# A four-layer graph kernel: the seam slot reordered, the last normalisation moved to a middle slot

**Trace summary.** The page is one execution under the profiler, slowest core; times in us unless marked ns, Lnnn a source line. Parts: engine busy times, 40 slices in busy tenths (PEclk is TensorE's granted clock), DMA queues, the critical chain, the costliest instruction groups (busy, mean ns, idle before and its releaser), DMA issues.

```text
span 2133.6 us, 34670 instructions
## 1 busy us (share of the span) xinstructions
PE 2043.6 (96%) x13500; PEld 1840.6 (86%) x13500; DVE 1609.4 (75%) x4339; ACT 1061.7 (50%) x1965; POOL 131.9 (6%) x198
## 2 busy tenths in 40 slices
PE   7899999999999999999999999999999999999997
PEld 6788888988888888888988888898888888888896
DVE  6477868778687787878777786877868787787875
ACT  5445536455453645546454553645545364453643
POOL 0000000000000000000100000000000000000000
PEclk9999999999999999999999999999999999999998
DMA  4100000000000000000000000000000000000000
GB/s 139 50 11 11 21 21 11 21 21 21 11 21 21 11 21 11 21 20 11 31 11 20 11 21 21 11 21 21 21 11 21 21 11 20 11 21 20 11 11 20
DMA packets 23652, 44.70 MB, mean 21 GB/s; under 512 B 2624, under 2 KB 2880, under 8 KB 23488
## 3 DMA queue, kind: packets, MB, share of 16 engines
q1 hardware_dynamic: 23488, 42.48, 5.7%
HBM read 25.70 MB, written 16.78 MB: 20 GB/s over the span
## 4 chain that ended last, share of the span: by engine, by line
PE 90%; ACT 4%; DVE 4%; issue 2%; DMA 0%; SPq 0%; POOL 0%; POOLq 0%; ACTq 0%; DVEq 0%
PE psum L494 11%; PE psum L479 11%; PE psum L332 10%; PE psum L419 6%; PE psum L340 6%; PE psum L468 6%; PE psum L519 5%; PE psum L525 5%; PE psum L520 5%; PE psum L469 5%; PE psum L336 5%; PE psum L423 3%; PE psum L506 3%; PE psum L575 2%; ACT xs L693 1%
## 5 line engine op out<-in xcount | busy, mean ns | idle before, releaser
L966 DVE TENSOR_TENSOR zs<-psum,zs 128x512 fp32r<-128x512 f32 (+1 forms) x456 | 262.9, 609 | 191.9 <-ACT zs L693 191.8
L693 ACT ACTIVATE zs<-psum 128x512 fp32r<-128x512 f32 (+1 forms) x456 | 235.8, 535 | 196.7 <-PE psum L479 164.5
L494 PE MATMUL psum<-xs,zs 128*128 128x256 f32 x2048 | 270.8, 285 | 0.0
L494 PEld LDWEIGHTS psum<-xs,zs 128*128 128x128 f32 x2048 | 258.1, 191 | 5.0
L693 ACT ACTIVATE full<-psum 128x512 f32<-128x512 f32 x160 | 94.8, 593 | 284.1 <-PE psum L494 146.5
L340 PE MATMUL psum<-ident,full 128*128 128x128 f32 x1220 | 172.3, 274 | 11.8 <-DMA full<-in_L_gnn_wk_dram 5.1
L419 PE MATMUL psum<-vs,zs 128*128 128x512 f32 x512 | 141.2, 397 | 26.0 <-ACT vs L693 26.0
L340 PEld LDWEIGHTS psum<-ident,full 128*128 128x128 f32 x1220 | 140.0, 141 | 28.5 <-issue 8.2
L693 ACT ACTIVATE vs<-psum 128x512 fp32r<-128x512 f32 x128 | 76.6, 598 | 131.7 <-PE psum L525 131.7
L332 PE MATMUL psum<-vs,zs 128*128 128x512 f32 x512 | 140.2, 396 | 0.7 <-ACT zs L693 0.7
L419 PEld LDWEIGHTS psum<-vs,zs 128*128 128x128 f32 x512 | 91.7, 188 | 54.2 <-DVE full L1225 36.1
(11 more groups left out here) (198 smaller groups left out, 5153.6 us busy)
## 6 DMA issues: line engine op xcount, KB each, us to landing
full<-in_x_dram SPq DMA_DIRECT2D x32, 512.0 KB, 3.5
out_dram<-full SPq DMA_DIRECT2D x32, 512.0 KB, 2.7
full<-in_L_gnn_W_lang_dram SPq DMA_DIRECT2D x2, 1024.0 KB, 5.4
full<-in_L_gnn_W_grav_dram SPq DMA_DIRECT2D x2, 1024.0 KB, 8.1
full<-in_L_gnn_W_O_dram SPq DMA_DIRECT2D x2, 1024.0 KB, 5.4
full<-in_L_gnn_W_V_dram SPq DMA_DIRECT2D x2, 1024.0 KB, 5.0
full<-in_adj_dram SPq DMA_DIRECT2D x1, 256.0 KB, 2.6
full<-in_L_gnn_bias_dram SPq DMA_DIRECT2D x1, 256.0 KB, 6.9
```

What stands on the lines that cost most here:

```text
L494: last = mm(halves(bank)[:, n, :], y[:, e, n * P:(n + 1) * P], HTH[s][:, e, :], start=(y is ZH[s][kind] and e == 0 and n == 0), stop=(y is ...
L693: return nc.scalar.activation(dst, src, func, **kw)
L966: return tt(dst, src, plain(hi), ALU.subtract)
```

**Old kernel.**

| what | before |
|---|---|
| time, median of 3 runs | 2135.47 us (2132.74 to 2135.55) |
| profiled execution | 2135.43 us, its span 2133.6 us |
| PE busy | 2043.6 us, 96% of the span |
| DVE busy | 1609.4 us, 75% |
| ACT busy | 1061.7 us, 50% |
| mean granted TensorE clock | 0.995 |
| x loads and stores | 32 each of 512 KB, 3.5 and 2.7 us to landing |

**Reference program.**

```python
# x: (32, 256, 512), adj: (256, 256)
x = _layernorm(x + L0(x, wq, wk, adj, bm))     # layer 0: attention over the 512 columns
x = _layernorm(x + L1(x, adj, ...))            # layer 1: two kernels, cosine and Gauss
x = _layernorm(x + einsum('bnf,nm->bmf', x, adj * adj) + bias)   # layer 2
x = _layernorm(x + L3(x, adj, ...))            # layer 3: as layer 1

def L0(x, wq, wk, wm, bm):
    scores = (wq . x)[:, None, :] + (wk . x)[:, :, None]      # (b, 512, 512)
    att = softmax(leaky_relu(scores), axis=-1)
    return relu(einsum('oc,bcm->bom', wm, einsum('bcn,bmn->bcm', x, att)) + bm)

def L1(h, mask, W_lang, W_grav, W_V, W_O, gate, log_sigma):
    z_l, z_g, v = h @ W_lang.T, h @ W_grav.T, h @ W_V.T
    A_l = relu(cosine(z_l, z_l)) without its diagonal
    A_g = exp(-dist2(z_g, z_g) / (2 sigma^2)) without its diagonal
    K = w * rownorm(A_l * mask) + (1 - w) * rownorm(A_g * mask)
    return (K @ v) @ W_O.T
```

**Patch.** The wait of `adj_x` for the row step moves from the front of the product to the third tile, and the tile order becomes 1, 2, 0, 3; tile 2 gets a wait of its own for the value split, which on DVE moves from the end of the slot before to behind `split_x`. On PE `k_rows` goes behind the projections of kind 1, part (0, 1), with `transpose_k` right behind it; `mix_values` goes ahead of part (2, 3) of these projections; the Gram product of kind 0 is cut in two, half of it ahead of each pair of attention tiles. ACT and DVE follow this order; ACT's x + bias (`shift_x`) goes behind the first Gram copy. The last normalisation (statistics on DVE, power on GpSimd, two operations on ACT) leaves the seam and is done in the next turn's middle slot of the same r, with buffers of its own; for that, layer 1's residual is written to X and no longer to CUR, the load of the next x waits until layer 2's split has read X (`x2l_ready`), the store waits for the moved normalisation, and the wait for the store moves from `add_kv` to the normalisation of layer 2.

```diff
-TILE_ORDER = (2, 1, 0, 3)
+TILE_ORDER = (1, 2, 0, 3)
...
             def store(s, j):
-                sp.wait_ge(cur0_ready[s], j * 3 + 3)
-                sp.wait_ge(cur1_ready[s], j * 3 + 3)
+                sp.wait_ge(last_ready[s], j * 2 + 2)
...
-                    sp.wait_ge(res_ready[s], i * 6 + 4)
+                    sp.wait_ge(x2l_ready[s], i * 2 + 2)
                     load(s, i + 1)
...
                 pe.wait_ge(xh_ready[s], j * 2 + 2)
-                pe.wait_ge(cos_ready[s], j * 2)
                 for t in TILE_ORDER:
                     cols = slice(t * P, (t + 1) * P)
                     if t == 1:
                         pe.wait_ge(gauss_ready[s], j * 4)
+                    if t == 2:
+                        pe.wait_ge(vl_ready[s], j * 4)
+                    if t == 0:
+                        pe.wait_ge(cos_ready[s], j * 2)
...
                 project_lo(s, js, l, 0, (0, 1))
                 project_lo(s, js, l, 0, (2, 3))
+                project_hi(s, js, l, 1, (0, 1))
                 if jn is not None:
                     k_rows(r, jn)
-                project_hi(s, js, l, 1, (0, 1))
+                if jr is not None:
+                    transpose_k(r, jr, 1, jn)
                 project_lo(s, js, l, 1, (0, 1))
                 if jr is not None:
-                    transpose_k(r, jr, 1, jn)
+                    mix_values(r, jr, 1, jn)
                 project_hi(s, js, l, 1, (2, 3))
                 project_lo(s, js, l, 1, (2, 3))
-                if jr is not None:
-                    mix_values(r, jr, 1, jn)
+                gram(s, js, l, 0, (0,))
                 if jn is not None:
                     aggregate(r, jn, (0, 1), jr)
-                gram(s, js, l, 0)
+                gram(s, js, l, 0, (1,))
...
+            def last_normalise(s, j):
+                act.wait_ge(last_shift_ready[s], j + 1)
+                for n in range(NT):
+                    run(CUR[s][:, n, :], CUR[s][:, n, :], ACT.Identity, scale=last_rstd[s][:, n:n + 1],
+                        bias=last_shift[s][:, n:n + 1]).then_inc(last_ready[s], 1)
...
                 split_kt(r, jr, 0)
+                if jr:
+                    last_normalise(r, jr - 1)
                 split_z(s, js, l, 1, 1)
...
+            def last_stats_var(s, j):
+
+                for n in range(NT):
+                    dve.wait_ge(res_ready[s], j * 6 + (4 + n + 1))
+                    own_later(s, nc.vector.bn_stats(last_stats[s][:, n, :], CUR[s][:, n, :]))
+                own_wait(s)
+                for n in range(NT):
+                    own_later(s, nc.vector.bn_aggr(last_mv[s][:, n, :], last_stats[s][:, n, :]))
+                own_wait(s)
+                ts(last_veps[s][:], last_mv[s][:, :, 1], EPS_LN, None, ALU.add).then_inc(last_var_ready[s], 1)
...
                 split_z(s, js, l, 0, 1)
+                if jr:
+                    last_stats_var(r, jr - 1)
                 split_z(s, js, l, 1, 0)
                 split_kt(r, jr, 0)
+                if jr:
+                    last_norm_shift(r, jr - 1)
                 split_z(s, js, l, 1, 1)
...
                 split_v(s, js, l, 0)
                 split_xt(r, jr, 1)
-                if s == 0:
-                    split_v(s, js, l, 1)
...
                 if jn is not None:
                     split_x(r, jn)
                 if jr is not None:
+                    split_v(r, jr, 1, 1)
                     kernel_rows(r, jr, 1)
                     kernel_mix(r, jr, 1)
```

More of the change, by code:

```diff
@@ L105, in gnn_stack @@
         rstd = [sbuf(f"rstd{s}", [P, NT]) for s in range(2)]
+        last_stats = [sbuf(f"last_stats{s}", [P, NT, 6]) for s in range(2)]
+        last_mv = [sbuf(f"last_mv{s}", [P, NT, 2]) for s in range(2)]
+        last_veps = [sbuf(f"last_veps{s}", [P, NT]) for s in range(2)]
         last_rstd = [sbuf(f"last_rstd{s}", [P, NT]) for s in range(2)]
@@ L781, in normalise @@
             def normalise(s, j, layer):
-                k = (0, None, 1, 2)[layer]
-                act.wait_ge(shift_ready[s], j * 3 + (k + 1))
-                scale, bias = (last_rstd, last_shift) if layer == 3 else (rstd, shift)
-                for n in ((0, 1) if layer == 3 else (1,)):
-                    src = psum[s][:, 2 + n, :] if layer == 2 else (CUR if layer else X)[s][:, n, :]
-                    run((CUR if layer else X)[s][:, n, :], src, ACT.Identity, scale=scale[s][:, n:n + 1],
-                        bias=bias[s][:, n:n + 1]).then_inc((cur0_ready, cur1_ready)[n][s], 1)
+                act.wait_ge(shift_ready[s], j * 2 + (layer // 2 + 1))
+                if layer == 2:
+                    act.wait_ge(stored[s], j * 16)
+                src, dst = (psum[s][:, 3, :], CUR[s][:, 1, :]) if layer == 2 else (X[s][:, 1, :], X[s][:, 1, :])
+                run(dst, src, ACT.Identity, scale=rstd[s][:, 1:2], bias=shift[s][:, 1:2]).then_inc(cur1_ready[s], 1)
+            def last_normalise(s, j):
[3 more added lines that the diff above has]
+                        bias=last_shift[s][:, n:n + 1]).then_inc(last_ready[s], 1)
             def split_xt(s, j, l):
@@ L905, in seam_slot @@
                 split_z(s, js, l, 0, 1)
+                if jr is not None:
+                    split_kt(r, jr, 1)
                 if jn is not None:
@@ L1042, in norm_stats @@
                     else:
[L1043 to L1045 removed]
+                        dve.wait_ge(res_ready[s], j * 6 + (layer * 2 + n + 1))
+                        src = X[s][:, n, :]
+                    own_later(s, nc.vector.bn_stats(stats[s][:, n, :], src))
             def norm_var(s, j, layer):
+                own_wait(s)
@@ L1058, in norm_shift @@
-                scale, bias = (last_rstd, last_shift) if layer == 3 else (rstd, shift)
-                stt(bias[s][:], mv[s][:, :, 0], -1.0, scale[s][:], ALU.mult, ALU.mult).then_inc(shift_ready[s], 1)
+                dve.wait_ge(rstd_ready[s], j * 3 + (layer + 1))
+                stt(shift[s][:], mv[s][:, :, 0], -1.0, rstd[s][:], ALU.mult, ALU.mult).then_inc(shift_ready[s], 1)
             def normalise(s, j, layer):
-                src = psum[s][:, 2, :] if layer == 2 else X[s][:, 0, :]
-                ts((CUR if layer else X)[s][:, 0, :], src, mv[s][:, 0, 0:1], rstd[s][:, 0:1], ALU.subtract,
+                if layer == 2:
+                    dve.wait_ge(stored[s], j * 16)
```

103 lines of the change are left out of this document (50 added, 53 removed).

**Predicted.** PE bounds the kernel, with winnable waits only in the seams: 66 us (15 x 4.39), less 2.7 us left at the adjacency product and 1.5 us for tight margins, is 62 us; 2135.4 - 62 = 2073 us, range 2066 to 2104.

**Effect.** Run time went down by 2.6%.

The changed kernel takes 2078.77 us (median of 4 runs, 2077.17 to 2080.11) against 2134.75 us of the kernel before (4 runs beside it, 2132.74 to 2135.55): ratio 0.9739, 95% interval 0.9724 to 0.9755, 2.6% less. Forecast were 2073 us, within 2066 to 2104. In the profiled execution 55.4 us went (span 2078.2 us in place of 2133.6); the mean granted clock is 0.995 before and 0.994 now, and 1.00 in the slots shown.

The account below looks back on a forecast made before the run.

Parts of the forecast that it names:

- The stalls: PE's waits before the adjacency product and the aggregation in both seams: 4.39 us a turn, 66 us over 15 turns.
- Adjacency product: Waits moved to their own tiles: first seam waits for nothing, second keeps 0.1 us plus 0.08 of refill, 0.18 a turn.
- Values early, Gram product in halves: Around the aggregation: early values and a split Gram product remove a stall of 1.05 us a seam.
- the margin at tile 2: Aggregation: ACT's cast of attention tile 2 ends near 1097.2, PE asks at about 1097.5, 0.3 us to spare.
- rival A: Attention-tile chain takes over, aggregation waits at tile 2 or values for their cast: 2087 us half, 2103 all; chance 0.15.
- changes of width: Splitting the Gram product adds two per seam on PE, between nothing and 5 us; taken as nothing.
- Seam's end and last normalisation: Normalised x ready 0.6 us or more ahead of the x transposes; moving the last normalisation to the middle slot costs nothing.
- rival C: Seam's end becomes the bound, PE keeping only 0.47 us per seam: 14 us lost, 2121 us; chance 0.05.
- the margin of 0.2 us: Middle slot: ACT's split for layer 2, delayed by the moved normalisation, is still ready 0.2 us before PE needs it.
- B: Middle slot's 0.2 us margin missed by some 0.3 us in each: 9 us back, 2082 us; chance 0.08.
- D: Slower: normalising pair holds ACT's queue in the middle slot; at 4.4 us late 2165 us; chance 0.04.
- Rival F: Weight loads cap the seams at 34.9 and 34.8 us, so only 2.3 us a turn are won: 2101 us; chance 0.03.

Follow-up runs that it names:

- e8: Adjacency tile order 3, 1, 2, 0 with tile 3 waiting for the masked cosine, on the changed kernel: 2075.67 us.
- e10: DVE's split of the last projection part moved behind the sums of attention tiles 2 and 3, on the changed kernel: 2075.21 us.
- e11: The edits of e8, e9 and e10 together, on the changed kernel: 2073.34 us.
- e1: The adjacency product's part alone (tile order, waits at their own tiles, value split moved), on the kernel before: 2113.88 us.
- e2: Row-step wait back at the front of the adjacency product with tile order 2, 1, 0, 3, on the changed kernel: 2115.70 us.
- e3: The values' product put back behind the last half projection on PE, on the changed kernel: 2103.10 us.
- e5: ACT's x + bias put back ahead of attention tiles 2 and 3, on the changed kernel: 2077.99 us.
- e7: DVE's attention tiles 2 and 3 moved ahead of the split of the last projection part, on the changed kernel: 2082.03 us.
- e6: The last normalisation put back in the seam, out of the middle slot, on the changed kernel: 2077.59 us.
- e9: Each bn_aggr waits for its own bn_stats again, not one wait for both, on the changed kernel: 2076.11 us.

**Why the prediction was right, and where it was off.**

**The stalls** were measured rightly: the 4.39 us a turn read off the starts are the 3.88 won and the 0.51 that e8 to e10 find as small prices (0.28 + 0.15 + 0.08, and 0.45 of it together in e11). The forecast had allowed 0.28 for such prices, and this difference of 0.23 us a turn, 3.5 us, is the larger part of the miss. The start of the program is the other: 1.9 us between the two profiles, which go with the lower clock of that execution (0.94 against 0.95) as in all the other profiles.

**Adjacency product**: right; its wait goes with the edit (e1) and comes back, longer than it was, when the wait stands at the front again (e2). The size of the price left (0.18 forecast; 0.12 by the starts, 0.08 by e8) was near, its place was not: the first tile just waits for ACT's exponentials, no later tile for the row step. The text took `k_rows` as unmoved and free; e1 shows that without the half projection ahead of it 0.59 us would have come back.

**Values early, Gram product in halves**: the size was right; one of the two reasons and the tight margin were wrong. The values were the stall: put back behind the half projection they cost 0.86 of its 1.04 us a seam (e3). The 1.33 us of x + bias were not: put back, they cost nothing (e5). The step that failed is the margin at tile 2, "near 1097.2: **0.3 us** to spare". ACT's cast of that tile in the changed kernel:

```profile
1071.63 0.63 ACT L700 ACTIVATE vs<-full 128x512 fp32r<-128x512 f32 x1 [0.58 <-DVE full L1132]
```

In the prediction's rows the seam begins 24.97 us later (1076.93 in place of 1051.96), so this cast ends at 1097.23 there, as predicted. PE's request did not come as predicted: its 1072.31 are 1097.28 there, and not 1097.5. The prediction took about 1.54 us of stall off 1099.04; with their refills the two stalls ahead of that place are 0.71 + 1.04 = 1.75 us. What was left of the 0.3 is 0.05 us, the time that PE also needed behind the cast in e3 (which ended near 1084.95). So PE pays 0.10 there and 0.04 at the sums: rival A, at 0.14 of its 1.05 us a seam. What could have made the cast earlier was DVE's split of the last projection part, which stands ahead of tile 2 and which the chain in the text did not name (e7, e10). The changes of width cost nothing that shows: behind the half Gram product e10's matmuls take the same 0.93 as elsewhere. (Rival A's own times are a little off: 2073 + 15 and 2073 + 31 are 2088 and 2104, where it has 2087 and 2103.)

**Seam's end and last normalisation**: right. The normalised x is 0.70 us ahead, rival C falls, and e6 would leave it 0.33 ahead. In the middle slot ACT's split for layer 2 did start 1.2 us later in the slot (16.45 us after its beginning at 997.18, against 15.26 after 1022.29 before) and PE's layer 2 came no later (17.36 against 17.35): the margin of 0.2 us held, B and D fall. ACT and PE there in the changed kernel:

```profile
1013.63 1.34 ACT L700 ACTIVATE xs<-full,rstd 128x512 fp32r<-128x512 f32 x2 [1.41 <-POOL rstd L1427]
...
1014.54 0.50 PE L581 MATMUL psum<-xs,w_hi 128*128 128x512 f32 x1
```

What the middle slots lost, 0.07 us each, came from the merged wait in the diff, to which the prediction gave no cost (e9). No wait for a DMA repeats in PE's list.

**Rival F** falls too: by its limit the seams would last 34.9 and 34.8 us, and they last 33.98 and 34.18. The share of the weight loads rose from 31.22 / 35.60 = 0.88 to 31.20 / 33.98 = 0.92 in the first seam, above the 24.46 / 27.44 = 0.89 of a middle slot that I had taken for full, so one slot's share is no cap for another's. The Trainium skill (Perfetto Trace Analysis, Identifying the Most-Contended Engine) judges what is left on TensorE by the busy share of the weight loads and the share of the peak FLOPs. Here the first of the two did rise as the stalls went, but the 0.89 that I took for its limit was none.

**What to carry to other kernels.**

Read a stall of a pipelined engine from the gap between starts: it gave 4.39 us a turn where the list gave less, and it finds waits of 0.1 us that no list shows. When a stall goes, the engine asks earlier by the stall and by its refill: take both off before you call a margin one. Then look at everything that stands ahead of the late tile, in DVE's queue as well as in ACT's: taking 1.33 us out of ACT's way won nothing, taking one split out of DVE's won 0.14 us a seam. Price the tidy-looking lines of a diff too: one merged wait cost 0.07 us in each of 32 slots, more than the moved normalisation, which cost nothing that could be measured.

**What the runs showed of the hardware beyond that.**

A wait that PE just misses costs more than its length: in the second seam 0.04 us of lateness brought a refill of 0.08 with it, and at tile 2 of the first seam PE paid 0.10 us with no lateness that its starts show (eight half-width matmuls, 0.12 apart from 1071.36, lead to about 1072.32, and its first matmul there starts at 1072.31).

Slot lengths of one kernel agree between two executions to 0.03 us, while the first slot of the program begins anywhere from 133.46 to 139.58 us, with the granted clock before it at 0.97 to 0.91. So an effect of 0.1 us a turn is measured from the slots of one profile, and not from a few whole times.
